# A kernel of tokens, layers and experts: centred residual with tokens on partitions

**Profile.** How to read it: one execution, slowest core, us unless ns; L and a number is a source line. 1 busy time by engine, 2 the same in 40 slices (tenths; PEclk the granted TensorE clock), 3 DMA queues, 4 the chain that set the end, 5 groups by cost and what they waited for, 6 DMA issues and landing times.

```text
span 235.9 us, 3347 instructions; the slowest of 8 cores (233.4 to 235.9 us)
## 1 busy us (share of the span) xinstructions
PE 185.6 (79%) x1040; PEld 152.7 (65%) x1040; DVE 157.3 (67%) x350; ACT 109.2 (46%) x271; POOL 131.8 (56%) x226
## 2 busy tenths in 40 slices
PE   0197574848798579688696876969899999999994
PEld 0165464747798477465574754748778888888883
DVE  0999999999994566558457485636774673763502
ACT  3997184848533646685776766434201101101000
POOL 3875969696963359879687698723714015013000
PEclk9999955555555999897979798899999999999999
DMA  3893000000000299012335000000000200200202
GB/s 85 218 316 110 3 0 3 0 0 3 0 0 0 76 251 329 21 23 102 123 87 158 0 3 0 0 3 0 3 0 0 92 0 0 90 3 0 89 0 89
DMA packets 4385, 13.45 MB, mean 57 GB/s; under 512 B 912, under 2 KB 1296, under 8 KB 4112
## 3 DMA queue, kind: packets, MB, share of 16 engines
q1 hardware_dynamic: 4368, 13.24, 18.4%
HBM read 11.14 MB, written 2.10 MB: 56 GB/s over the span
## 4 chain that ended last, share of the span: by engine, by line
PE 46%; DVE 7%; POOL 6%; ACT 3%; issue 3%; DVEq 0%; POOLq 0%; ACTq 0%
PE banks L1499 24%; PE banks L1452 7%; PE banks L1460 4%; POOL l_rstd L1012 2%; PE banks L1417 2%; POOL wf L1017 2%; ACT squares L1305 2%; PE banks L1531 2%; PE banks L1424 1%; PE banks L1516 1%; PE banks L1439 1%; DVE xn L1108 1%; DVE hT L1118 1%; POOL row L1034 1%; PE banks L1410 1%
## 5 line engine op out<-in xcount | busy, mean ns | idle before, releaser
L733 PE MATMUL k_ps<-xs,ys 128*64 128x32 f32 x256 | 29.4, 291 | 14.8 <-DVE ys L584 10.8
L733 PEld LDWEIGHTS k_ps<-xs,ys 128*64 128x64 f32 x256 | 28.0, 221 | 16.2 <-DVE ys L584 15.5
L1499 PE MATMUL banks<-wf,x_hi 128*128 128x512 f32 x128 | 36.7, 403 | 0.0
L1499 PEld LDWEIGHTS banks<-wf,x_hi 128*128 128x128 f32 x128 | 23.1, 189 | 5.1
L1452 PE MATMUL banks<-y2l,w 128*128 128x256 f32 x64 | 24.5, 529 | 0.9 <-ACT y2l L1325 0.3
L1017 POOL TENSOR_TENSOR wf<-wf_raw,wf 128x472 fp32r<-128x472 f32 x18 | 22.2, 1259 | 0.5 <-POOL rot L108 0.5
L1499 PE MATMUL banks<-wf,x_lo 128*128 128x512 f32 x64 | 20.7, 395 | 0.0
L1334 ACT ACTIVATE s<-banks,b_sb 128x256 f32<-128x256 f32 x32 | 14.9, 474 | 10.4 <-PE banks L1452 10.3
L1012 POOL TENSOR_TENSOR l_rstd<-var,minus_half 128x2 f32<-128x2 f32 x16 | 11.2, 704 | 14.6 <-ACT squares L1305 13.8
L1452 PEld LDWEIGHTS banks<-y2l,w 128*128 128x128 f32 x64 | 13.3, 246 | 8.8 <-ACT s L1334 4.3
L1023 POOL TENSOR_SCALAR r_ve<-r_mv 128x1 f32<-128x1 f32 x4 | 0.9, 222 | 32.0 <-DVE r_mv L1205 32.0
(11 more groups left out here) (230 smaller groups left out, 453.1 us busy)
## 6 DMA issues: line engine op xcount, KB each, us to landing
wf_raw<-in_experts SPq DMA_DIRECT2D x8, 708.0 KB, 5.7
w<-in_w_t SPq DMA_DIRECT2D x2, 1024.0 KB, 11.4
out<-row SPq DMA_DIRECT2D x8, 256.0 KB, 2.1
row<-in_txt SPq DMA_DIRECT2D x2, 512.0 KB, 7.3
kT<-in_row_bias SPq DMA_DIRECT2D x2, 512.0 KB, 10.9
win_sb<-in_win_t SPq DMA_DIRECT2D x1, 512.0 KB, 4.6
par<-in_tok_a SPq DMA_DIRECT2D x2, 128.0 KB, 3.5
c_in_sb<-in_tok_c SPq DMA_DIRECT2D x4, 64.0 KB, 2.7
```

What stands on the lines that cost most here:

```text
L733: mm = pe.matmul(k_ps[g % 2][0:NB, first + h], y[:, r, h].rearrange("p a b -> p (a b)"), x[:, r, h].rearrange("p b a -> p (b a)"), start=T ...
L1499: mm = pe.matmul(dst[:, half(h)], x, w, start=(start and k == 0), stop=(stop and k == 2))
```

**Old kernel.**

| | before |
|---|---|
| time, median of 3 runs | 237.41 us (237.27 to 237.91) |
| profiled execution, its own time | 237.67 us |
| span of the profiled execution, slowest core | 235.9 us (all cores 233.4 to 235.9) |
| TensorE busy | 185.6 us, 79% of the span |
| VectorE busy | 157.3 us, 67% |
| GpSimd busy | 131.8 us, 56% |
| ScalarE busy | 109.2 us, 46% |
| TensorE on the chain that ended last | 46% of the span |
| first stage | 0 to 78.7 us |
| layers | 78.7 to 152.4 us |
| passage | 152.4 to 169.0 us |
| slots and the last store | 169.0 to 235.9 us |

**Computes.**

```python
h = tok(x)                      # 128 tokens of 1024 values for each item
h = concatenate([h, txt])       # 256 tokens of 1024
a = layernorm(h) @ Win.T + bin  # DIM = 128
for l in range(4):
    y = silu(layernorm(a) * l1w + l1b)
    a = a + sconv(y) * scl      # a recurrence along the tokens
    y = layernorm(a) * l2w + l2b
    a = a + silu(y @ W1.T + b1) @ W2.T + b2     # DFF = 512
h = h + (layernorm(a) * lnl_w + lnl_b) @ Wout.T + bout
x = layernorm(h)
out = h + experts(x)            # base product 1024x1024, gate, low rank 8x16
```

**Patch.** The residual is kept centred and with tokens on partitions (`hc`). In PSUM it is set by one product with the identity (`add_state`), and the mix and the back product are added to it there; VectorE copies the sum to `hc` after each half. For that the weights of the back product and its bias are centred in the layers' first three steps by TensorE (`center_weights`), and the projection's weights are centred in the first stage from both sides, so that its result is stored without a turn. Even steps let the first half lead, odd steps the second; in even steps the back product stands half before and half after the mix. The hidden products use three banks instead of two; the weights' load ring has three buffers instead of four. The last normalization goes through the same lines as those of the layers, two output products stand in the passage and the first slot has none, and the first slot begins with the base product. Several small powers, sums and the gate's weights are made by other engines or in fewer operations.

```diff
...
-LOAD_RING = 4
+LOAD_RING = 3
...
-def place(hT, i):
+def place(hc, i):
     t = TILE_OF[i]
-    return hT[:, t // 2, (t % 2) * P:(t % 2 + 1) * P]
+    return hc[:, t // 2, t % 2]
...
+            def row_eps(at):
+                dve.wait_ge(mv_made, at.stop)
+                dve.tensor_scalar(var_eps[:, at], mv[:, at, 1], EPS, None, ALU.add).then_inc(ve_made, 1)
+            def scale_items(i, of):
+                dve.wait_ge(rstd_made, max(1, i - BATCH + 2))
+                dve.scalar_tensor_tensor(place(hc, i), of, rstd[:, i:i + 1], bin_row[:], ALU.mult, ALU.add).then_inc(items_made, 1)
...
-            def turn_projected(i):
-                pe.wait_ge(projected_made, i + 1)
-                pe.transpose(turn_bank[i], projected[i], ident[:]).then_inc(hT_turned, 1)
...
-            def mean_weights():
-                pe.wait_ge(win_in, 32)
-                for c in range(KC):
-                    mm = pe.matmul(text_ps[:, 0:DIM], minus_mean[:], win[:, c], start=(c == 0), stop=(c == KC - 1))
-                mm.then_inc(win_mean_done, 1)
...
             def center_weights():
-                pe.wait_ge(win_mean_moved, 1)
+                pe.wait_ge(center_made, 1)
+                pe.wait_ge(win_centered, 1)
                 for k, bank in enumerate(winc_bank):
-                    pe.matmul(bank, ident[:], win[:, 4 * k:4 * k + 4], start=True, stop=False)
-                    pe.matmul(bank, ident[:], win_mean[:].unsqueeze(1).to_broadcast([P, 4, DIM]), start=False,
-                              stop=True).then_inc(winc_done, 1)
+                    for c in range(4):
+                        at = slice((4 * k + c) * P, (4 * k + c + 1) * P)
+                        mm = pe.matmul(bank[:, c], win[:, at], center[:], start=True, stop=True)
+                    mm.then_inc(winc_done, 1)
...
-            for k in range(2 * BATCH):
+            for k in range(2, 2 * BATCH):
                 turn_text(k)
-            for i in range(BATCH):
-                project(i)
+            center_bin()
             for n in range(N_BLOCK):
                 expand(n)
+                if n in (5, 9):
+                    project(0 if n == 5 else 1)
             pe.wait_ge(dve_tables, TABLES * N_CHUNK)
...
-        t_ps = [banks[:, b, SEQ:2 * SEQ] for b in (6, 7)]
...
-        m_ps = [banks[:, 5 + j % 2] for j in range(FC)]
-        o_ps = banks[:, 7, 0:SEQ]
-        f_ps = banks[:, 0].rearrange("p (k d) -> p k d", k=4)
+        m_ps = [banks[:, 5 + j % 3, 0:SEQ] for j in range(FC)]
+        low_ps = banks[:, 3, 0:P]
+        ag_ps = banks[:, 0, 0:2 * AG].rearrange("p (k n) -> p k n", k=2)
...
+        def first_leads(i):
+            return i % 2 == 0
...
-            def store_second(u):
-                l = u // BATCH
-                dve.wait_ge(o_done, u + 1)
-                dve.scalar_tensor_tensor(state(u), o_ps, vec[:, l, B2:B2 + 1], state(u), ALU.add, ALU.add).then_inc(res_made, 1)
+            def copy_first(u):
+                dve.wait_ge(var_made[0], u + 1)
+                dve.wait_ge(centered[0], u + 1)
+                dve.tensor_copy(hc[:, u % BATCH], c_ps[u % BATCH]).then_inc(copied[0], 1)
+            def copy_second(u):
+                dve.wait_ge(var_made[1], u + 1)
+                dve.wait_ge(centered[1], u + 1)
+                if u == 0:
+                    dve.wait_ge(weights_made, 1)
+                dve.tensor_tensor(hc[:, u % BATCH], c_ps[u % BATCH], b2_row[:, u // BATCH].unsqueeze(1).to_broadcast([P, CH, P]),
+                                  ALU.add).then_inc(copied[1], 1)
...
+                if first_leads(i):
+                    if one >= BATCH:
+                        copy_first(one)
+                    normalize(0, one)
                 if two is not None:
+                    copy_second(two)
                     normalize(1, two)
...
-            mixed_stats(0)
+            normalize(0, UNITS)
+            copy_second(UNITS - 1)
             normalize(1, UNITS - 1)
-            mixed_normal(0)
             mixed_low(0)
+            mixed_low(1)
             residual(0)
             row_normal(0)
-            store_second(UNITS - 1)
             row_low(0, 0)
-            mixed_stats(1)
-            mixed_normal(1)
+            residual(1)
+            normalize(0, UNITS + 1)
...
+            def move_weights(k):
+                act.wait_ge(weights_done, k + 1)
+                dst = b2_row[:] if k == 0 else w2c[:, k - 1]
+                act.activation(dst, weights_ps[k], ACT.Copy).then_inc(weights_made, 1)
...
-                        act.wait_ge(o_done, u)
-                    act.activation(s[:, j], m_ps[j][:, 0:SEQ], ACT.Silu, bias=b1_sb[:, l, j:j + 1]).then_inc(s_made, 1)
+                        act.wait_ge(centered[0], BATCH + u)
+                    act.activation(s[:, j], m_ps[j], ACT.Silu, bias=b1_sb[:, l, j:j + 1]).then_inc(s_made, 1)
...
-            def center_first(u):
+                    pe.matmul(banks[:, bank, SEQ:SEQ + P], ident[:], ident[:], start=True, stop=True)
+            def add_state(b, last):
+                return pe.matmul(c_ps[b], ident[:], hc[:, b], start=True, stop=last)
+            def first_of(u):
+                add_state(u, True).then_inc(centered[0], 1)
+            def state_before_mix(u):
+                pe.wait_ge(xn_made[0], u + 1)
                 if u >= BATCH:
-                    pe.wait_ge(res_made, u - BATCH + 1)
-                    pe.wait_ge(y2_made, u - BATCH + 1)
-                for c in range(CH):
-                    mm = pe.matmul(c_ps[u % BATCH][:, c], state(u)[:, c * P:(c + 1) * P], center[:], start=(c == 0), stop=(c == CH - 1))
-                mm.then_inc(centered[0], 1)
-            def center_state(u):
-                for c in range(CH):
-                    pe.matmul(c_ps[u % BATCH][:, c], state(u)[:, c * P:(c + 1) * P], center[:], start=(c == 0), stop=False)
+                    pe.wait_ge(copied[0], u - BATCH + 1)
+                add_state(u % BATCH, False)
...
+            def center_weights(k):
+                if k < 2:
+                    pe.wait_ge(late_rows_moved, k + 1)
+                else:
+                    pe.wait_ge(weights_made, k - 1)
+                for c in range(FC):
+                    w = vec[:, c, B2:B2 + 1].to_broadcast([P, P]) if k == 0 else w2_raw[:, k - 1, c * P:(c + 1) * P]
+                    mm = pe.matmul(weights_ps[k][:, c], w, center[:], start=True, stop=True)
+                mm.then_inc(weights_done, 1)
+            def hidden(u):
                 l = u // BATCH
                 pe.wait_ge(y2_made, u + 1)
                 if u > 0:
                     pe.wait_ge(s_made, FC * u)
+                for j in range(FC):
+                    if j >= 3:
+                        pe.wait_ge(s_made, FC * u + j - 2)
+                    pe.matmul(m_ps[j], w1[:, l, j * P:(j + 1) * P], y2[:], start=True, stop=True).then_inc(m_done, 1)
+            def state_before_back(u):
+                pe.wait_ge(xn_made[1], u + 1)
+                pe.wait_ge(copied[1], u + 1)
+                add_state(u % BATCH, False)
+            def back(u, js=range(FC)):
+                l = u // BATCH
                 for j in js:
-                    if j == 1:
-                        pe.wait_ge(y_made, min(u + 2, UNITS))
-                    if j >= 2:
-                        pe.wait_ge(s_made, FC * u + j - 1)
-                    pe.matmul(m_ps[j][:, 0:SEQ], w1[:, l, j * P:(j + 1) * P], y2[:], start=True, stop=True).then_inc(m_done, 1)
-            def back(u):
-                l = u // BATCH
-                if u > 0:
-                    pe.wait_ge(res_made, u)
-                for j in range(FC):
                     pe.wait_ge(s_made, FC * u + j + 1)
-                    mm = pe.matmul(o_ps, w2[:, l, j], s[:, j], start=(j == 0), stop=(j == FC - 1))
-                mm.then_inc(o_done, 1)
+                    for c in range(CH):
+                        mm = pe.matmul(c_ps[u % BATCH][:, c], s[:, j, c * P:(c + 1) * P], w2c[:, l, j], start=False,
+                                       stop=(j == FC - 1 and c == CH - 1))
+                if js[-1] == FC - 1:
+                    mm.then_inc(centered[0], 1)
...
             def slot(t, p, after):
-                low_and_gate(t, p)
-                if after > 0:
-                    turn_zn(t + 1)
+                if t > 0:
+                    low_and_gate(t, p)
                 base(t, p, [0, 1])
-                if after > 0:
+                if t == 0:
+                    low_and_gate(t, p)
+                    turn_normal(0, UNITS + 1)
+                if t > 0 and after > 0:
                     output(t + 1)
                 base(t, p, [2])
-                turn_low(t, after > 0)
+                turn_low(t)
                 base(t, p, [3, 4, 5])
                 if after > 0:
                     turn_rows(t + 1)
                 base(t, p, [6])
-                if after > 1:
-                    pe.wait_ge(low_lo_made, made(t, 1))
```

(189 more changed lines are left out.)

307 lines of the change are left out of this document (129 added, 178 removed).

**After the run.** New time over old: 0.967, so faster.

| | before | after |
|---|---|---|
| time, median of 4 runs each | 237.34 us (236.97 to 237.91) | 229.52 us (229.21 to 229.97) |
| ratio, 95% interval | 1 | 0.967 (0.9643 to 0.9697) |
| span, median of the eight cores (slowest) | 234.5 us (235.9) | 226.1 us (227.4) |
| to the first product of the layers | 77.6 us | 75.7 us |
| from there to the first mix product (step 0) | 7.3 us | 9.1 us |

The kernel became faster by 7.8 us, where 13.9 us were forecast (from 237.41 to 223.5 us). The last four rows are differences of start times in the two traces, each the median of the eight cores; their changes (-1.9, +1.8, -5.8, -2.3 us) add up to 8.2 us, near the 8.4 us of the spans.

The account below looks back on a forecast made before the run. The prediction took a chain, not an engine, to bound the layers. Minus 8, plus 1, minus 2.8, minus about 2 and minus 1.5 us made minus 13 to 14 us, so 223.5 us, between 217 and 231.

Parts of the forecast that it names:

- The store and the centring product leave the chain: Layers' steps: the back product adds onto the centred state in PSUM, about 1.2 us a step, minus 8 us over seven steps.
- The third bank may give a little more: Layers' hidden layer, 3.11 us for its eight parts: a third bank may give a little more, with no size stated.
- GpSimd caps the gain: Layers' steps: GpSimd, busy for 37.67 of 47.90 us, keeps all its work, which limits the gain; no size stated.
- three load buffers ask for transfers later: Layers' weight loads: three buffers in place of four request transfers later; no size in the sum.
- the way to a slower kernel: Layers: GpSimd splits and third-buffer waits set steps at 9.5 us or more, copies delay normalization; about 239 us, slower 0.08.
- Plus 1 us for the weights centred in the first step: Layers' first step: centring the weights there adds 1 us.
- Moving an output product out of the slot removes 2.8 us: First slot, full at 17.00 of 17.00 us: one output product, taken as half of 24 products' 5.62 us, leaves.
- the passage gives 2 us more: Passage: starting the base product before the low half is ready and dropping extra statistics gives about 2 us.
- The end of the first stage gives 1.5 us: End of the first stage: the turn back and its store, ending with 0.37 us, go, minus 1.5 us.

**Why the forecast had the direction but twice the size.**

The main cause of the 7.8 us lies in the layers' steps 1 to 7, which fell from 65.2 to 59.4 us (median of the cores): filler products (products of TensorE whose result nothing reads) hold the granted clock at full speed, and the chain of a step is shorter. The passage and the slots gave 2.3 us more, and the first stage and the first step cancel. Three things make up the 5.8 us, 4.8 + 4.1 - 3.1, taken in this order:

- *The granted clock.* The kernel before ran most steps at a mean granted clock of 0.82 or 0.83 and 9.40 to 9.95 us. With filler products in each step and nothing else changed, all steps had full clock, the seven took 60.4 us, and the kernel took 232.4 us against 237.05 us. TensorE had been busy for 7.57 of 9.40 us in such a step and had waited for the normalized rows in one piece of 1.31 us; the step that kept full clock had the same wait (1.30 us), so which step falls stays open. (The Trainium skill, page "TensorE: Matmul & The Clock Gate", Part 1, calls the throttled state the default and says that activity releases it; the traces agree, 0.82 or 0.83 in most steps without fillers and 1.00 in all with them.) In the new kernel the same fillers are worth less: without them it took 231.29 us, 1.8 us more.
- *The shorter chain.* With four load buffers the changed kernel's seven steps took 56.3 us, 4.1 us less than those of the old kernel at the same full clock; this holds all that the change does in the steps beside fillers and ring. With the store and a product that sets the state put back between back product and squares, the changed kernel took 5.9 us longer (235.39 against 229.52 us).
- *The ring of three load buffers* takes back 3.1 us of it (59.4 against 56.3 us). With a fourth buffer the kernel took 226.03 us, 3.5 us less: ScalarE no longer waits 3.2 us for a transfer in step 4, and that step falls from 11.1 to 7.8 us.

That the measured time lies in the stated range of 217 to 231 us is in part luck: the forecast gave the fillers no price, and without them the changed kernel took 231.29 us.

Point by point, as the prediction put it:

1. *The store and the centring product leave the chain, 1.2 us a step, 8 us in seven steps.* The price of the part was right: with it put back, the new kernel's steps that no load held up took 1.2 us more each. What was wrong is that the whole of it was counted as gain. At equal clock the step fell from 8.63 us (old kernel with fillers) to 8.04 us (new kernel with four load buffers), by 0.59 us. With the part put back, those steps of the new kernel took 9.27 us on the mean, more than the old kernel's 8.62 us with it, so the rest of the new step is some 0.6 us longer than that of the old; no run shows what makes it so. What the traces show is that other engines leave the new step no room (point 3). And the old step of 9.4 us was taken as a fixed sum of rows, while 0.69 us of its mean (65.2 to 60.4 us, over seven) came from the clock. The mean clock of 0.86 stood in a row that was shown with the forecast, which read only the busy times in it.
2. *The third bank may give a little more.* The hidden product took 3.11 us in the step of before, 2.50 us in the old kernel at full clock, and 1.97 us after. The last 0.5 us lie with the banks, the order of waits or what else the change moved there; two banks in the new kernel were not run.
3. *GpSimd caps the gain, and three load buffers ask for transfers later.* The ring was named, as the way to a slower kernel, and was not in the sum; it cost 3.5 us. The cap was named too, and given no number. At full clock GpSimd works for 7.4 to 7.9 us in each of steps 2 to 7, 7.6 us on the mean, in the old kernel and in the new, so that of the old step's 8.62 us about 1.0 us at most was to be had without taking work from it. With four load buffers the step is 7.5 to 8.3 us, and the traces show it full: GpSimd works for 7.51 of 7.51 us in step 6, TensorE with its fillers for 8.31 of 8.32 us in step 7; with one fixed order in all steps the chain of waits lies on GpSimd from step 2 into step 7. That is read from traces; no run took work from GpSimd, and so how much of the missing 0.6 us a step is its share stays open.
4. *Plus 1 us for the weights centred in the first step.* Step 0 grew by 1.8 us, which cancels the first stage. In the trace it is not the weights: two copies of ScalarE (1.19 us), which now wait for the statistics of the same bank, stand ahead of the first SiLU of the layers. That is read from the trace alone:

```profile
79.98 0.62 DVE late_stats L1116
80.62 1.19 ACT row L1378 x2
81.84 0.55 ACT banks L1390
```

5. *Moving an output product out of the slot removes 2.8 us, and the passage gives 2 us more.* Passage and slots gave 2.3 us. The product was sized wrongly: it is six of the 24 products that took 5.62 us, 1.4 us, not half of them. The first slot, up to the second slot's gate and low-rank products, fell by 1.2 us, from 18.99 to 17.80 us, and TensorE now stands still in it for 1.26 us until the gate's weights are made. The passage, with the product in it, fell by 0.66 us, from 12.60 to 11.94 us. The windows of the kernel before, between these borders:

```profile
core 5: us, PE busy (x) PEld busy (x) DVE busy (x) ACT busy (x) POOL busy (x), PEclk, DMA share, GB/s
152.40:165.00 12.60, 10.39 (x64) 8.80 (x65) 6.14 (x14) 5.71 (x14) 3.37 (x6) 1.00 0.01 1
165.00:183.99 18.99, 18.40 (x96) 15.10 (x96) 12.12 (x34) 3.08 (x8) 8.43 (x9) 1.00 0.00 1
```

   With the product put back in the slot the kernel took 230.76 us, 1.2 us more; the stretch from the last mix product to the end grew by 0.6 us on the two cores that kept full clock and by 1.9 us on the six that lost it.
6. *The end of the first stage gives 1.5 us.* It gave 1.9 us.

What was not needed: with one fixed order in all steps and four load buffers, the kernel took 225.41 us, against 226.03 us with the alternating order; by the intervals of the two ratios (0.9473 to 0.953 and 0.9511 to 0.9555) the alternation gains nothing.

**What to carry to other kernels.**

Read the granted clock of each step before adding up the chain: the same step with and without full clock (8.60 and 9.40 us here) tells what of the chain is the clock, and a few filler products in the wait bring that back without any restructuring. Before counting what leaves a chain as gain, see how long the other engines work in a step: here GpSimd's 7.6 us left 1.0 us of 8.62. When a change speeds up a loop and also takes a buffer from a prefetch ring, price the transfer against the new step, not the old one: here a load of 4.62 us held up a step of 8.2 us by about 3 us. And count the products in a merged row of the profile before taking a share of it.

**What was not expected of the hardware.**

Useful work can act as a filler: with one output product of 1.4 us moved from the passage to the slot behind it, six of eight cores lost the full clock (means of 0.94 in the passage and 0.95 in the slot on the slowest), and the stretch to the end grew by 1.9 us instead of the 0.6 us of the two cores that kept it.

The same program loses the clock in different places on different cores. Without the fillers in the new kernel, its seven steps took 59.7 us on one core and 63.0 us on another; with them 59.05 to 60.07 us, and with fillers and four load buffers 56.3 us on all eight cores.
